# A four-layer sandwich kernel on one core: prologue order, key waits, two layernorms and FFN side chains rearranged

**Profiler page.** The page is one execution under the profiler, slowest core; times in us unless marked ns, Lnnn a source line. Parts: engine busy times, 40 slices in busy tenths (PEclk is TensorE's granted clock), DMA queues, the critical chain, the costliest instruction groups (busy, mean ns, idle before and its releaser), DMA issues.

```text
span 889.0 us, 14080 instructions
## 1 busy us (share of the span) xinstructions
PE 740.5 (83%) x5340; PEld 480.7 (54%) x5340; DVE 607.8 (68%) x1083; ACT 513.8 (58%) x684; POOL 396.8 (45%) x456
## 2 busy tenths in 40 slices
PE   1766677778876778887789979799999999999995
PEld 0443233233332223233257867587778778778885
DVE  5797898699987999998535774757855564452213
ACT  1465578569886688899964554445424433343332
POOL 3033347553203030000664755558558566656763
PEclk9898799799998999999999998999999999999998
DMA  4000000300010000100000100041011011011000
GB/s 106 1 1 1 2 1 15 105 1 1 2 48 24 1 1 1 49 1 1 1 1 17 32 24 24 2 166 48 25 49 63 10 48 48 25 49 48 24 1 24
DMA packets 19588, 24.29 MB, mean 27 GB/s; under 512 B 3105, under 2 KB 17953, under 8 KB 18497
## 3 DMA queue, kind: packets, MB, share of 16 engines
q1 hardware_dynamic: 19520, 23.38, 8.2%
HBM read 20.17 MB, written 2.16 MB: 25 GB/s over the span
## 4 chain that ended last, share of the span: by engine, by line
PE 44%; DVE 31%; ACT 10%; issue 6%; POOL 4%; DMA 2%; SPq 2%; ACTq 0%; POOLq 0%; DVEq 0%
DVE pmax L813 19%; PE pair L1569 5%; PE pair L1570 5%; PE pair L1571 5%; ACT pexp L903 4%; PE pair L1014 3%; PE pair L1032 3%; PE pair L1530 2%; PE pair L1534 2%; PE pair L1531 2%; PE pair L1563 2%; PE pair L1564 2%; PE tail L1051 2%; DVE act L1377 1%; DVE tok L1413 1%
## 5 line engine op out<-in xcount | busy, mean ns | idle before, releaser
L813 DVE TENSOR_REDUCE pmax<-pair 128x2 f32<-128x1024 f32 (+2 forms) x290 | 303.6, 1098 | 44.5 <-PE pair L1014 30.6
L903 ACT ACTIVATE pexp<-pair 128x1024 bf16<-128x1024 f32 x273 | 272.7, 1022 | 62.4 <-PE pair L1038 34.8
L1377 DVE TENSOR_TENSOR act<-act,pair 128x512 f32<-128x512 f32 x96 | 65.8, 686 | 168.7 <-ACT act L1286 168.3
L1217 POOL TENSOR_TENSOR hid<-act,hid 128x512 fp32r<-128x512 f32 x96 | 125.3, 1306 | 74.5 <-ACT hid L1258 74.5
L1032 PE MATMUL pair<-qmt,kz 64*128 64x512 bf16 (+3 forms) x640 | 117.2, 366 | 38.6 <-DVE pmax L813 31.5
L1014 PE MATMUL pair<-kz,qt 64*128 64x512 bf16 (+3 forms) x640 | 118.5, 375 | 29.8 <-ACT pexp L903 14.8
L1258 ACT ACTIVATE hid<-act 128x512 fp32r<-128x512 f32 x96 | 60.5, 630 | 143.4 <-POOL act L1246 116.6
L656 POOL CAST qtok<-negm 128x16 bf16<-128x16 f32 (+1 forms) x17 | 4.2, 249 | 242.9 <-DVE negm L826 242.8
L1246 POOL TENSOR_TENSOR act<-act,wb 128x512 f32<-128x512 f32 x62 | 85.7, 1382 | 46.9 <-DVE act L1377 46.8
L1286 ACT ACTIVATE act<-pair 128x512 f32<-128x512 f32 x96 | 57.0, 593 | 69.5 <-PE pair L1571 41.8
L1032 PEld LDWEIGHTS pair<-qmt,kz 64*128 64x128 bf16 x640 | 35.7, 95 | 102.9 <-issue 92.9
(11 more groups left out here) (218 smaller groups left out, 1455.3 us busy)
## 6 DMA issues: line engine op xcount, KB each, us to landing
wb<-router_rows SPq DMA_DIRECT2D x8, 1024.0 KB, 4.7
stage<-in_wg SPq DMA_DIRECT2D x8, 256.0 KB, 2.7
stage<-in_wu SPq DMA_DIRECT2D x8, 256.0 KB, 3.0
stage<-in_wd SPq DMA_DIRECT2D x8, 256.0 KB, 5.3
out_x<-x SPq DMA_DIRECT2D x3, 512.0 KB, 2.9
x<-in_x SPq DMA_DIRECT2D x4, 256.0 KB, 3.4
kz<-kstack SPq DMA_DIRECT2D x8, 128.0 KB, 2.6
stage<-in_w1t SPq DMA_DIRECT2D x2, 512.0 KB, 4.4
```

What stands on the lines that cost most here:

```text
L813: ins = nc.vector.tensor_reduce(pmax[s % 2][:, R * t + pr:R * t + pr + 3:2, c], ps[:, :, at:at + w], AX.X, ALU.max)
L903: nc.scalar.activation(pexp[n % PEXP][:, :, 0:w], pair[score_no[it] % 3][:, :, 0:w], ACT.Exp, scale=DH ** -0.5).then_inc(S["exp_done"], 1)
L1217: g.tensor_tensor(hid[n % 3][1][:], act_s[n % 3][:], hid[n % 3][0][:].bitcast(F32), ALU.subtract).then_inc(S["lo_done"], 1)
L1377: vv.tensor_tensor(act_s[n % 3][:], act_s[n % 3][:], pair[n % 2][:, 1, :], ALU.mult).then_inc(S["mul_done"], 1)
```

**Old kernel.**

| what | before |
|---|---|
| median of 3 runs | 892.3 us (891.27 to 893.6) |
| profiled execution, its own time | 890.79 us |
| its span | 889.0 us |
| busy PE / DVE / ACT / POOL | 740.5 / 607.8 / 513.8 / 396.8 us |
| 0 to 20 us: PE, DVE busy | 3.88, 10.49 us |
| 140 to 160 us: PE, DVE, POOL busy | 12.75, 13.41, 16.72 us |
| 260 to 280 us: PE, DVE, POOL busy | 14.06, 13.74, 8.04 us |
| 300 to 320 us: PE, DVE busy | 15.92, 19.80 us |
| 450 to 470 us: PE, DVE busy | 16.12, 10.88 us |
| 520 to 540 us: PE busy, granted clock | 15.26 us, 0.83 |
| 560 to 640 us: PE busy | 76.10 us |

**Computes.**

```python
# 1 attention: 16 query heads, 4 key heads, D = 16, causal, T = 2048
q = x @ Wq + bq; k = x @ Wk + bk; v = x @ Wv + bv
q = q * cos + rotate_half(q) * sin; k = k * cos + rotate_half(k) * sin
p = softmax(where(causal, (q k^T) * D**-0.5, min)); out = (p v) @ Wo
# 2 FFN, hidden 1024
hidden = fwht(silu(x @ W1.T) * (x @ W3.T)); out = hidden @ W2.T
# 3 mixing over the 256 features
out = x @ (Wr + Wc) + bias            # 256x256 decay matrices
# 4 eight experts, F = 256, weights from a router
w = golden_weights(sigmoid(x @ Wr / temperature))
out = sum_e w[e] * ((silu(x @ Wg[e]) * (x @ Wu[e])) @ Wd[e])
```

**Modification.** Constants: `KEYS` 6 to 7, `NEXT_ROUTE` 5 to 3, `FIRST_ROUTE` gone. In the prologue the first transpose waits for the identity alone and not for all five constant loads. One of the four rope tiles of block 0 goes to GpSimd, which also copies the values of block 0. The first maxima stand ahead of the second half of the keys. Block 1's keys go by DMA too, and a step waits for its block's new keys only at its first tile on the diagonal. The second half of the layernorm of blocks 2 and 3 goes from VectorE to GpSimd, tile by tile. The decay matrices move to steps 12 to 14. A few late copies go from ScalarE to VectorE. In the FFN stage the side chains start in another order.

```diff
-QKV_AT = {0: (1, 1), 3: (2, 0), 7: (3, 3)}
+QKV_AT = {0: (1, 1, (2, 3, 4, 5)), 3: (2, 0, (1, 2, 4, 4)), 7: (3, 4, (5, 6, 7, 8))}
 BESIDE = {
     0: [(1 + t + ROPE_AFTER, ("rope", 1, t)) for t in range(TB)],
-    1: [(1, ("ln_stats", ("in", 2))), (2, ("decay", 0)), (3, ("ln_apply", ("in", 2)))],
-    2: [(0, ("zero", 2)), (3, ("ln_stats", ("in", 3))), (3, ("decay", 1))],
+    1: [(1, ("ln_stats", ("in", 2))), (2, ("ln_apply", ("in", 2))), (3, ("ln_tile", 2, 0)), (4, ("ln_tile", 2, 1))],
+    2: [(2, ("ln_tile", 2, 2)), (3, ("ln_tile", 2, 3)), (3, ("ln_stats", ("in", 3)))],
     3: [(4, ("ln_apply", ("in", 3))), (4, ("rope", 2, 0))],
-    4: [(1, ("rope", 2, 1)), (9, ("rope", 2, 2))],
-    5: [(1, ("rope", 2, 3)), (9, ("decay", 2))],
-    6: [(1, ("ln_apply", ("post", 0))), (1, ("x1", 0)), (9, ("decay", 3))],
-    7: [(1, ("prep13", 0)), (5, ("prep13", 1)), (9, ("rope", 3, 0))],
+    4: [(1, ("rope", 2, 1)), (4, ("zero", 2)), (9, ("rope", 2, 2))],
+    5: [(1, ("rope", 2, 3)), (9, ("ln_tile", 3, 0)), (11, ("ln_tile", 3, 1))],
+    6: [(1, ("ln_tile", 3, 2)), (3, ("ln_tile", 3, 3)), (9, ("prep13", 0))],
+    7: [(1, ("prep13", 1)), (9, ("rope", 3, 0))],
     8: [(1, ("zero", 3)), (3, ("rope", 3, 1)), (9, ("rope", 3, 2))],
     9: [(2, ("rope", 3, 3)), (9, ("prep13", 2))],
-    10: [(2, ("prep13", 3)), (10, ("hadamard", 0))],
-    11: [(5, ("w2T", 0, 0)), (7, ("w2lo", 0, 0)), (9, ("w2T", 0, 1)), (11, ("w2lo", 0, 1))],
-    12: [(12, ("hadamard", 1))],
-    13: [(5, ("w2T", 1, 0)), (7, ("w2lo", 1, 0)), (9, ("w2T", 1, 1)), (11, ("w2lo", 1, 1))],
+    10: [(2, ("prep13", 3)), (17, ("hadamard", 0))],
+    11: [(10, ("w2T", 0, 0)), (12, ("w2lo", 0, 0)), (13, ("w2T", 0, 1)), (15, ("w2lo", 0, 1))],
+    12: [(1, ("hadamard", 1)), (14, ("decay", 0))],
+    13: [(1, ("decay", 1)), (5, ("w2T", 1, 0)), (7, ("w2lo", 1, 0)), (9, ("w2T", 1, 1)), (11, ("w2lo", 1, 1)),
+         (14, ("decay", 2))],
+    14: [(1, ("ln_stats", ("post", 0))), (3, ("ln_apply", ("post", 0))), (3, ("x1", 0)), (16, ("decay", 3))],
...
-    plan = ln(0) + [("xT", 0), ("ln_stats", ("in", 1))] + [("qkv", 0, t) for t in range(TB)]
+    plan = ln(0) + [("xT", 0)] + [("qkv", 0, t) for t in range(TB)]
     plan += [("rope", 0, t) for t in range(TB)]
-    plan += [("kT", 0, 0), ("qT", 0), ("kT", 0, 1), ("ln_apply", ("in", 1))]
+    plan += [("ln_stats", ("in", 1)), ("kT", 0, 0), ("qT", 0)]
...
-    plan.append(("qT", 1))
+    plan += [("ln_apply", ("in", 1)), ("kT", 0, 1), ("qT", 1)]
...
-        return [([("evac", b)], 1), ([("yT", b)], 1), ([("ls", ("f", b))], STATS),
-                ([("lf", ("f", b))], 1), ([("add", ("f", b))], 1)]
+        return [([("evac", b)], 2 if b else 1), ([("yT", b)], 1), ([("ls", ("f", b))], STATS),
+                ([("lf", ("f", b))], 1 if b else 2), ([("add", ("f", b))], 1)]
...
-    chains.append([1, [([it], 1) for it in LAST_BLOCK] + [([("gate",)], 1)] + rows(1)])
+    chains.append([1, [([it], 1) for it in LAST_BLOCK[:4]] + rows(1) +
+                   [([("ln_stats", ("post", NB - 1))], STATS), ([("ln_apply", ("post", NB - 1))], 2),
+                    ([("x1", NB - 1)], 1), ([("gate",)], 1)]])
...
-        if n == FIRST_ROUTE:
-            chains.append([slot, before_experts(0)])
...
-                chains.insert(0, [0, after_ffn(b) + (mixing(0) if b == 0 else [])])
+                chains.append([0, after_ffn(b) + (mixing(0) + before_experts(0) if b == 0 else [])])
                 if b + 2 < NB:
-                    chains.append([0, rows(b + 2)])
+                    chains.insert(0, [0, rows(b + 2)])
...
+        BY_POOL = (("rope", 0, 0),)
+        COPIES_BY_DVE = [x for x in plan1 if x[0] == "qmT" and x[1] >= NS - 2] + [("o_evac", NS - 2), ("x1T", 0)]
...
-            eng.tensor_tensor(kv[:, :, :, 0:DH], heads_k[0], heads_k[1], ALU.add)
-            last = eng.tensor_copy(v[:, tile, :].rearrange("p (g d) -> p g d", d=HP)[:, :, 0:DH],
-                                   qkv[:, t, h * DH:NQKV].rearrange("p (g d) -> p g d", d=DH))
-            if t == TB - 1:
-                last.then_inc(S["roped"], 1)
+            last = eng.tensor_tensor(kv[:, :, :, 0:DH], heads_k[0], heads_k[1], ALU.add)
+            if b:
+                last = values(eng, b, t)
+            last.then_inc(S["roped"], 1)
+
+        def values(eng, b, t):
+
+            return eng.tensor_copy(v[:, TB * b + t, :].rearrange("p (g d) -> p g d", d=HP)[:, :, 0:DH],
+                                   qkv[:, t, (G * R + G) * DH:NQKV].rearrange("p (g d) -> p g d", d=DH))
+
+        def zero(pool, b):
+
+            nc.gpsimd.memset(kz[:, :, :, B * b:B * (b + 1)].bitcast(U32), 0).then_inc(S["zeroed"], 1)
+            pool.wait_ge(S["zeroed"], b)
...
+                elif it[0] == "ln_tile":
+                    b, t = it[1:]
+                    k = lnb[("ln_stats", ("in", b))]
+                    if t == 0:
+                        pool.wait_ge(S["rs_ready"], rs_no[("ln_apply", ("in", b))] + 1)
+                    xt = xn_tile(b, t)
+                    link(nc.gpsimd.tensor_scalar(xt, x1[:, TB * b + t, :], mvb[:, k % 3, t, 0:1], None, ALU.subtract))
+                    ins = nc.gpsimd.tensor_scalar(xt, xt, rsb[:, k % 3, t:t + 1], None, ALU.mult)
+                    if t == TB - 1:
+                        ins.then_inc(S["xn_ready"], 1)
...
+                    if it[1] == 0:
+                        for t in range(TB):
+                            pool.wait_ge(S["misc_drained"], misc_no[("qkv", 0, t)] + 1)
+                            pool.wait_ge(S["roped"], TB)
+                            ins = values(nc.gpsimd, 0, t)
+                        ins.then_inc(S["v_first"], 1)
...
+            for t in range(TB):
+                nc.vector.tensor_scalar(dtmp[:, t, :], src[:, t, :], mvb[:, k % 3, t, 0:1], None, ALU.subtract)
             dve.wait_ge(S["sd_ready"], k + 1)
             link(nc.vector.reciprocal(rsb[:, k % 3, :], sdb[:, k % 3, :]))
-            for t in range(TB):
-                ins = nc.vector.tensor_scalar(dtmp[:, t, :], src[:, t, :], mvb[:, k % 3, t, 0:1], None, ALU.subtract)
-            link(ins)
             for t in range(TB):
...
-                        pe.wait_ge(S["ld_const"], 80)
+                        pe.wait_ge(S["ld_ident"], 16)
...
-                            if qb < 2:
-                                pe.wait_ge(S["misc_drained"], misc_no[("kT", qb, g // 2)] + 1)
-                            else:
-                                pe.wait_ge(S["kz_loaded"], 16 * R * (qb - 1))
+                            if qb == 0:
+                                pe.wait_ge(S["misc_drained"], misc_no[("kT", 0, g // 2)] + 1)
                     ps = score_pair(it)
                     if it == ("max", 0, 0):
+                        pe.wait_ge(S["ld_const"], 64)
                         pe.wait_ge(S["ld_swap"], 96)
+                    if qb and max_tiles(s)[i][0][2] == qb:
+                        pe.wait_ge(S["kz_loaded"], 16 * R * qb)
```

More of the change, by code:

```diff
@@ L68 @@
 ROPE_AFTER = 2
-KEYS = 6
+KEYS = 7
 TURNS = 2
@@ L200, in attention_plan @@
             at(3, ("oT", s - 1))
+            at(4, ("norm", s - 1))
         if s + 2 < NS:
-            at(max(n // 2 - 2, 1), ("qT", s + 2))
+            at(max(n // 2 - 1, 1), ("qT", s + 2))
         if g == 0 and s:
[L204 to L208, removed]
+            at(6, ("aT", qb - 1))
+            at(7, ("y", qb - 1, 0))
+            at(9, ("y", qb - 1, 1))
         if g == 2 and qb + 1 < NB:
@@ L212, in attention_plan @@
         if s in QKV_AT:
-            nb, base = QKV_AT[s]
+            nb, base, turns = QKV_AT[s]
             at(base, ("xT", nb))
             for t in range(TB):
-                at(base + t + 1, ("qkv", nb, t))
+                at(turns[t], ("qkv", nb, t))
         for i, it in BESIDE.get(s, ()):
@@ L256, in ffn_plan @@
     SPLIT = 2
-    WEIGHTS = 3
+    WEIGHTS = 4
     VECTOR_COST = {"lsf": 18, "lsm": 18, "lsd": 30, "lse": 18, "lsz": 18, "lfm": 13, "lfe": 13, "add": 11,
@@ L261, in ffn_plan @@
     VECTOR_SLOT = 22
-    NEXT_ROUTE = 5
-    FIRST_ROUTE = 19
+    NEXT_ROUTE = 3
     SPLITS = {C0 + 4 * e: ("split_gu", e) for e in range(E - 2)}
@@ L284, in before_experts @@
                  ([("route", b)], 1), ([("routeT", b)], 1), ([("route_exp", b)], 1)] +
-                [([("weigh", b, k)], WEIGHTS if k == 3 else 1) for k in range(4)] +
+                [([("weigh", b, k)], (WEIGHTS if b else 3) if k == 3 else 1) for k in range(4)] +
                 [([("wT", b), ("rows", b, 0)] + ([("rows", b, 1)] if b == 0 else []), 1)])
@@ L377, in sandwich_kernel @@
     lnf = index_of(plan2, ("ls",))
+    rs_no = {it: i for i, it in enumerate(x for x in plan1 if x[0] == "ln_apply" and (
+        x[1][0] == "post" or x[1][0] == "in" and x[1][1] >= 2))}
     split_no = index_of(plan2, ("split_gu", "split_dn"))
@@ L488, in sandwich_kernel @@
         for name in (
-                "ld_const ld_x0 ld_x1 ld_x2 ld_x3 ld_w ld_small "
```

(75 more changed lines are left out.)

**Effect.** New time over old: 0.9822, so faster.

The changed kernel takes 875.72 us (median of 4 runs, 872.84 to 877.47) where the kernel before takes 892.0 us (4 runs, 891.27 to 893.6). The ratio is 0.9822, with a 95% interval from 0.98 to 0.9843: 15.9 us of 892.0 are gone (14.0 to 17.8). The profiled execution after took 877.47 us, the slowest of the four, with a span of 875.7 us.

What follows compares the result with a forecast made beforehand. Up to 450 us VectorE's maxima were taken to bound the kernel, in the second stage TensorE's matmuls. Prologue 5, attention 8 and second stage 2 us sum to 15 us, giving 877 us, range 866 to 888.

Steps and rivals of the forecast that it cites:

- The key wait: Attention: the wait of 4.6 us for a block's keys goes wholly, other tiles being scored before the diagonal; 4 us gained.
- The wait for GpSimd's split: Attention, 140 to 160 us: the 4.7 us wait shrinks as decay work leaves GpSimd, though layernorm tiles come in; 2 us.
- The layernorms taken off VectorE: Attention: two layernorm halves leave VectorE, for a gain of about 2 us.
- The prologue: Start of the kernel: first transpose, rope tiles with value copies, and second pair of key copies together gain 5 us.
- The first transpose: Prologue: it waited 2.66 us for the last constant loads, which it doesn't need; about 2 us go.
- The rope tiles on VectorE: Prologue: four in a row at 1.64 us each; one to GpSimd and the value copies gone saves about 2 us.
- The second pair of key copies: Prologue: these copies, 2.13 us, move behind the first maxima; half of it, 1 us, is gained.
- The second stage: After attention: TensorE's side-chain waits of 4.7 and 3.7 us and smaller ones can go, new ones come; 2 us net.
- The way to the other side: Attention, 140 to 160 us: full GpSimd delays splits, against some 5 us waits; 898 us, chance 0.07 for slower by over 0.3%.

**Why the prediction was right in sum and wrong in its steps.**

**The time, 877 us for a measured 875.7, and the direction** came out as forecast, but the sum holds steps that were too large, too small and misplaced, and they offset each other; that 15 us were forecast and 16 measured is in good part luck.

**The main cause of the gain is two stalls of attention, and they were worth more than forecast.** In the first TensorE waited 4.6 us at the first tile of block 2 for keys that this tile does not read; in the second it waited 4.7 us for GpSimd's split of a step's maxima, which stood behind Hadamard work that had waited for a weight load. The kernel before with only these two removed, the key wait of blocks 2 and 3 moved to the diagonal and the Hadamard work moved behind the split of the maxima, took 879.25 us against 892.19 (ratio 0.9887, 0.9855 to 0.9919), where the whole change has 0.9822. So 10 of the change's 16 us come from them alone by the ratios, and 13 by the medians. Undone in the changed kernel the key wait cost 12 us, of which 6.2 stand at the place of the old stall and 5.5 at one that block 1's keys have only since they come by DMA, and the Hadamard work cost 6. Beyond the two stalls the rest of the change is worth 3.5 us by the medians and 6 by the ratios.

**The key wait, counted with 4 us,** had the right mechanism and too small a size. Moved alone in the kernel before it gave 884.89 us against 891.49, and 6.9 us between GpSimd's splits of the maxima of steps 7 and 8 (34.46 to 27.52 us). The wait's own 4.6 us were counted, and what came behind it was not: TensorE had stood still for 4.6 us and came out at a granted clock of 0.55 over the next 7 us, too slow to feed VectorE's maxima: TensorE was busy for 6.71 of these 7 us and VectorE for 4.08, and without the stall VectorE was busy for 6.33. In the changed kernel a wait of 2.16 us at the same step was followed by 8 us at 0.50, and it has 4.5 of the 6.9 us. A wait of 1.91 us at that place, in the kernel before with both stalls removed, left the clock at 1.00, so not every wait has this price. In the 7 us behind the stall of the kernel before the chain advances by 0.11 us for a pair of 128-column matmuls on 64 rows each, and by 0.06 before the stall. The Trainium skill, "TensorE: Matmul & The Clock Gate", section "Wait — 56ns, not 53.3ns?", gives 106.7 and 55.6 ns between 128-column matmuls at the two clocks; this trace agrees, with 0.11 and 0.06 us for such a pair.

**The wait for GpSimd's split, counted with 2 us,** was put in the wrong place. The prediction set the 4.7 us between 140 and 160 us, where GpSimd was busiest, and blamed rope and decay work. The chain shows the wait at 274 us, and the split was late because six Hadamard operations of 1.27 us stood in front of it, which had themselves waited for a weight load that was queued behind the keys of block 3. GpSimd's low busy time there (8.04 us of 20) hid this, since an engine that waits for a DMA holds up the next item of its list just as one that works. With this work put back the changed kernel took 882.01 us, and with the decay matrices put back 877.26 us, which its interval doesn't tell from 875.72.

**The layernorms taken off VectorE, counted with 2 us,** gave no more than that, and nothing clear of the noise: with them back the kernel took 877.22 us (ratio 0.9844, 0.9818 to 0.9871, against 0.9822). VectorE took the 5.3 us of work mostly out of its idle time.

**The prologue, counted with 5 us,** gave about a third. The lead at the split of step 2 is 1.4 us; over the eight traces with this prologue that split comes at 53.4 us on average (51.5 to 54.4), over the three with the old one at 55.0 (54.4 to 55.7). The three terms of the sum came out unlike. The first transpose, counted with 2 us, starts 3.5 us earlier. The lines of the kernel before and then of the changed one:

```profile
11.87 1.02 PE tail L962 x8
...
30.31 2.49 DVE pmax L813 x4
```

```profile
8.32 1.05 PE tail L1007 x8
...
24.17 2.13 ACT kz L926 x2
26.35 0.61 PE tail L1036 x4
...
27.97 2.48 DVE pmax L854 x4
30.45 1.14 DVE pmax L849
```

The rope tiles on VectorE, also counted with 2 us, gave nothing: four took 6.2 us (15.49 to 21.68) and the three that are left take 6.5 (12.60 to 19.14), because the first of them took 3.6 us instead of 1.64 while GpSimd did its own; see the last section. The second pair of key copies, counted with 1 us, was moved behind two maxima only. These two start at 22.57 us instead of 27.28, but the others come behind the copies as before, and lead by 2.3 us (27.97 against 30.31), no more than the copies do (24.17 against 26.52). From there to step 2 another 0.9 us is lost, for a cause that stays open.

**The second stage, counted with 2 us,** gave nothing. The waits of 4.7 and 3.7 us went or shrank to 1.4, and others grew from 3.0 to 7.5 us and from 0.4 to 4.1; with the old list the kernel took 875.79 us.

**What the prediction did not have.** Steps 2 to 7 became 9.0 us shorter. VectorE has 7.2 us less to do there. The DMA way of block 1's keys accounts for 3.1 us of the stretch and the layernorms for 0.9, each by one trace with that part undone, and the 0.9 is within the spread of the traces; the decay work for none. Some 5 us of the 9.0 stay open. One more piece of work that moved out, the statistics of block 0's second layernorm (some 2.1 us on VectorE), now stands in step 14, and whether it and the other moved items make the rest was not tried. Against this stands the loss of 5.0 us behind step 14. With the late copies back on ScalarE the kernel took 873.02 us, and 3.2 us of the 5.0 are gone, though by the times alone it is not told from the changed kernel. The remaining 1.9 us are open. The candidates are those statistics and the granted clock (0.98 in this stretch, 1.00 in the kernel before); the decay work is worth at most 0.7 us of them by one trace, as the stretch took 75.8 us with it moved back and 76.4 in the changed kernel.

**The way to the other side,** GpSimd late with the splits because it got layernorm tiles, did not come: from 60 to 450 us TensorE waited 0.7 us in all for a split in the changed kernel, against 5.1 before.

**What to carry to other kernels.**

Place a wait at the first instruction that reads the new data, not at the head of the stage: at the start of block 2 TensorE had sixteen tiles of old keys to score while the new ones were on their way. Before moving work off a busy engine, look for the items in the in-order list of each helper that wait for a DMA, since whatever stands behind them is late however idle the helper is. And look behind a stall of TensorE at the granted clock: here a wait of 4.6 us cost 6.9, and the same stretch took 27.5 us at 1.00 and 30.0 at 0.83 with the same work on VectorE.

**What the runs showed of the hardware that was not expected.**

These operations of VectorE took longer while GpSimd worked on tiles beside it. These are the rope tiles of the changed kernel in VectorE's timeline, the first with GpSimd's own rope tile from 11.99 to 16.08 us, the second without:

```profile
13.15 0.80 DVE L599 TENSOR_TENSOR rot<-qkv,cos 128x320 bf16<-128x320 bf16 x1
...
15.48 0.75 DVE L608 TENSOR_TENSOR ktok<-rot 128x256 bf16<-128x256 bf16 x1
...
16.53 0.33 DVE L599 TENSOR_TENSOR rot<-qkv,cos 128x320 bf16<-128x320 bf16 x1
...
17.40 0.28 DVE L608 TENSOR_TENSOR ktok<-rot 128x256 bf16<-128x256 bf16 x1
```

The same operation on the same shape takes 0.80 us beside GpSimd and 0.33 alone. So moving one rope tile to GpSimd saved VectorE 1.64 us, with the copy of the values, and cost it 2.2 (3.63 us from 12.60 to 16.23 for the first tile, 1.46 to 17.69 for the second). The layernorm has the same: in the kernel before, four subtractions took 2.01 us beside GpSimd's rope (94 us) and 0.88 while GpSimd was idle (24 us):

```profile
94.54 2.01 DVE L751 TENSOR_SCALAR dtmp<-x,mvb 128x256 bf16<-128x256 bf16 x4
```

```profile
23.94 0.88 DVE L751 TENSOR_SCALAR dtmp<-x,mvb 128x256 bf16<-128x256 bf16 x4
```

The Trainium skill, "GPSIMD Engine Reference", section "8. Key points", states that GpSimd shares its SBUF interfaces with VectorE and contends with VectorE's instructions in a two-port mode or with two SBUF inputs. The traces agree for the operations with two inputs, at 0.80 against 0.33 us. The subtraction has one tile as input and took 0.50 against 0.22 us each; no run shows in which mode it ran.
